# Attention scores of two heads by two query tiles in one visit of TensorE, with the third unit's own root and later copies of two units

## The chip, the cores and the metric

The kernel runs on one core of one Trainium2 chip. The metric is the device time of one execution in microseconds (us), from the first to the last instruction and what lies around them. Engines are named as the profile names them: PE is TensorE's matmul, PEld its weight load, DVE is VectorE, ACT is ScalarE, POOL is GpSimd and SP is the engine that issues the DMAs. PSUM is the memory of 8 banks into which PE writes and from which DVE and ACT read; one bank holds 512 f32 columns.

## The reference

`x` is 32 batch elements of 256 nodes with 128 features, `adj` one 256 by 256 matrix for all.

```
h = relu(layernorm(x))
x = x + gnn0(h, adj)      # two graph convolutions, then LSTMs over windows of 1 to 4 nodes
h = relu(layernorm(x))
x = x + gnn1(h, adj)

# gnn1, for 4 heads of 32 features
xp = L_norm @ h;  x1 = relu(layernorm(xp @ Wc + bc) * g1 + be1) + h
q, k, v = x1 @ Wq, x1 @ Wk, x1 @ Wv
scores = where(adj > 0, q k^T / sqrt(32), -1e9)
o = softmax(scores) @ v
x2 = layernorm(x1 + o @ Wo + bo) * g2 + be2
out = layernorm(x2 + gelu(x2 @ W1 + b1) @ W2 + b2) * g3 + be3
```

## The kernel before, in words

The program has four stages one after another: the first graph convolutions and the largest eigenvalue, the LSTM steps (until 374 us of the profiled execution), the attention part of `gnn1` (to about 748 us), and its MLP. The change touches the third.

In that stage the work is cut into 16 units of two batch elements, so a unit has 512 nodes or 4 tiles of 128 nodes (`UT = 4`). Each engine runs a list that is written out by hand: a function `body(unit, par, back, more)` for a unit, called by `walk`, which writes the first two and the last two units out and runs units 2 to 13 in a loop of two units. Engines meet only at semaphores, which the class `Count` numbers by unit. An engine's `body` mixes steps of neighbouring units: PE's weighs the last values of unit - 1 and makes `x1` transposed, q, k, v and the first two score steps of unit + 1, and the first product of unit + 2.

For one unit the chain is this. `make_u` (ACT) normalises X with `rstd` and `nmr`; `xp` and `conv` (PE, with a copy `xpT` by ACT between them) make the graph product and the product with Wc; DVE's `conv` adds the bias and writes `t1`; `moments_t1` takes its mean and variance (DVE); `rstd_of` takes the root (POOL); `normalise(0, ...)` writes `z1` (ACT); `scale` multiplies and adds two rows (POOL, two operations); `make_x1` writes `x1` (DVE); `turn_x1` transposes it (PE), ACT copies it to `x1T`, and `qkv` makes q, k and v (PE), each of which ACT copies as a high part and DVE as the rest.

The scores follow in four steps a unit. Step s fills two PSUM banks (0 and 1, or 2 and 3) with 4 pieces of 128 queries by 256 keys. Before the change a step is one query tile by four heads, in two halves: `score(unit, s, half)` puts the mask into one piece of each bank (a matmul of 256 columns with the identity) and adds three products of the split q and k for one head in each bank. A head's features are 32 rows of the array, so the two heads of a half stand in two groups of rows and run at once. Between the halves PE does other work. Behind the second half DVE takes the four maxima in one instruction (`row_max`), ACT the four exponentials (`exps`), PE transposes them (`turn_p`), ACT and DVE copy them as two f16 parts, PE weighs v (`weigh_v`), and DVE divides (`make_o`). A step may start when the exponentials of the step two before are done, since both use the same banks.

DVE's list sets the order of what it does for all this. In the loop it is: `row_max` of step 0, the copies of the former step 3, `moments_t1`, `row_max` of step 1, `make_o`, copies, `make_o`, `row_max` of step 2, copies, `make_x1`, `make_o`, `row_max` of step 3, `add_o` and its moments, the rests of q, k and v, `make_o`, copies, and `conv` of the unit after next. The next round begins with `row_max` of step 0.

At the start of the stage X still lacks the LSTM's result: PE turns the states of the units into banks 2 to 5 (`turn_h`), and DVE (`add_x`) or ACT and POOL (`copy_h`, then an addition) add them. The roots of units 0 and 1 are taken by POOL by themselves (`rstd_of_first`); all later units (`REST`) wait until the moments of all of X are there, for one root on ACT (`root_of_rest`), which needs a table load for the root and another one for the exponential after it.

## Time and profile before

| what | before |
|---|---|
| median of 3 runs | 832.6 us (831.25 to 833.31) |
| profiled execution | 828.86 us, of it a span of 827.0 us |
| PE busy in the span | 751.4 us (91%) |
| DVE, ACT, POOL busy | 669.4 us (81%), 625.6 us (76%), 322.1 us (39%) |
| mean granted TensorE clock | 0.969 of full speed |

Busy times are unions of an engine's instructions. The profiled execution was shorter than the median by 3.7 us; starts and durations in the rows below are its own.

### The profile page before, as it was taken

What the parts mean: (1) busy time and instruction counts of PE and PEld (TensorE: products, weight loads), DVE (VectorE), ACT (ScalarE), POOL (GpSimd) and SP (SyncE); (2) the same over time, 40 slices, a digit from 0 to 9 for tenths busy, and PEclk for the clock granted to TensorE, in tenths of its full rate; (3) what the DMA queues carried; (4) which work ended last, traced back from release to release, by engine and by line L of the source; (5) the groups of instructions that cost most, each with busy time, mean ns of one, the idle gap of its engine ahead of it and who ended that gap; (6) DMA issues with size and microseconds to landing.
All of it is one profiled execution on the core that took longest, in us unless ns stands there. A gap on an engine that the chain in (4) does not pass through costs nothing.

```text
span 827.0 us, 17754 instructions
## 1 busy us (share of the span) xinstructions
PE 751.4 (91%) x6105; PEld 544.2 (66%) x6105; DVE 669.4 (81%) x1567; ACT 625.6 (76%) x1246; POOL 322.1 (39%) x386
## 2 busy tenths in 40 slices
PE   4999987889999999986579999999999999998892
PEld 3999975644445444436357888888888887776562
DVE  6799886998888887877658888888888888885667
ACT  2787766997877777664378888888888888884774
POOL 5375870000000000006422455555555555544765
PEclk9999998999999999998779999999999999999997
DMA  8000000000000000001000000000000000000112
GB/s 326 19 2 1 1 1 0 1 1 0 1 1 1 1 0 1 1 0 59 1 1 2 2 2 1 0 0 0 0 0 0 0 0 0 1 2 2 39 65 101
DMA packets 6104, 13.16 MB, mean 16 GB/s; under 512 B 929, under 2 KB 2466, under 8 KB 5794
## 3 DMA queue, kind: packets, MB, share of 16 engines
q1 hardware_dynamic: 6050, 12.47, 4.1%
q8 instruction: 30, 0.49, 0.3%
q14 instruction: 24, 0.20, 0.1%
HBM read 8.28 MB, written 4.19 MB: 15 GB/s over the span
## 4 chain that ended last, share of the span: by engine, by line
PE 41%; ACT 4%; DVE 4%; POOL 3%; issue 2%; POOLq 0%; DVEq 0%; ACTq 0%
PE ps L1813 8%; PE ps L1824 7%; PE ps L1837 5%; PE ps L1748 3%; PE ps L1807 3%; PE ps L1761 3%; PE ps L1862 3%; PE ps L1786 2%; PE ps L1755 2%; PE ps L1788 2%; PE ps L1791 2%; PE ps L1779 2%; PE ps L1852 1%; ACT y L1447 1%; ACT z L1346 1%
## 5 line engine op out<-in xcount | busy, mean ns | idle before, releaser
L883 PE MATMUL ps<-room,W 128*128 128x512 f16 (+2 forms) x546 | 119.8, 370 | 4.0 <-ACT go_l L929 3.7
L1365 ACT ACTIVATE prob<-ps,negmax 128x256 f32<-128x256 f32 x256 | 100.8, 486 | 4.7 <-DVE negmax L1523 3.7
L1189 POOL MEMSET V<- 128x16 f16 x4 | 0.4, 202 | 248.8 <-issue 248.8
L883 PEld LDWEIGHTS ps<-room,W 128*128 128x128 f16 x546 | 52.6, 98 | 66.0 <-ACT go_l L929 9.0
L1523 DVE TENSOR_REDUCE negmax<-ps 128x4 f32<-128x1024 f32 x64 | 78.3, 1224 | 11.8 <-PE ps L1813 11.2
L1531 DVE TENSOR_TENSOR probT<-ps,probT 128x512 f16<-128x512 f32 x128 | 82.2, 683 | 6.0 <-ACT probT L1374 5.6
L1374 ACT ACTIVATE probT<-ps 128x512 f16<-128x512 f32 x128 | 69.3, 595 | 10.6 <-PE ps L1824 10.6
L929 ACT ACTIVATE l_room<-ps,bias,gate_unscale 128x512 f32<-128x512 f32 (+2 forms) x82 | 62.4, 761 | 19.4 <-PE ps L883 16.5
L1824 PE MATMUL ps<-ident,prob 128*128 128x128 f32 x512 | 69.1, 278 | 4.2 <-ACT prob L1365 4.1
L883 PE MATMUL ps<-hhi_l,W 128*128 128x512 f16 (+2 forms) x256 | 68.6, 370 | 0.0
L997 DVE SCALAR_TENSOR_TENSOR go_l<-go_l,gg_l 128x512 f32<-128x512 f32 (+2 forms) x66 | 44.5, 674 | 29.8 <-ACT gg_l L938 29.3
L1824 PEld LDWEIGHTS ps<-ident,prob 128*128 128x128 f32 x512 | 57.1, 142 | 9.3 <-ACT prob L1365 4.8
L1208 POOL TENSOR_TENSOR z<-z,l_room 128x512 f32<-128x512 f32 x32 | 40.8, 1275 | 48.0 <-ACT z L1346 48.0
L1196 POOL TENSOR_TENSOR ve<-mo,eps 128x4 f32<-128x4 f32 x32 | 6.5, 204 | 125.1 <-DVE mo L222 125.1
L1837 PEld LDWEIGHTS ps<-V,probT 128*128 128x128 f16 x1536 | 45.4, 96 | 10.3 <-DVE o_sb L1540 3.3
L1837 PE MATMUL ps<-V,probT 128*128 128x33 f16 x1536 | 49.2, 178 | 3.0 <-DVE o_sb L1540 3.0
L938 ACT ACTIVATE gg_l<-cell_l 128x512 f32<-128x512 f32 (+2 forms) x50 | 29.8, 617 | 28.2 <-DVE cell_l L990 28.2
L1807 PE MATMUL ps<-maskb,identb 128*128 128x256 bf16 x256 | 49.0, 273 | 0.6 <-issue 0.5
L1813 PE MATMUL ps<-k_hi,q_hi 32*128 32x256 f32 x256 | 49.4, 383 | 0.0
L429 POOL TENSOR_SCALAR room<-X,rstd,nmr 128x128 f32<-128x128 f32 x64 | 38.2, 612 | 19.4 <-DVE u_lo L506 18.5
L883 PEld LDWEIGHTS ps<-hhi_l,W 128*128 128x128 f16 x256 | 25.1, 98 | 27.8
L883 PE MATMUL ps<-hlo_l,W 128*128 128x512 f16 (+2 forms) x128 | 42.1, 370 | 0.0
(227 smaller groups left out, 2131.1 us busy)
## 6 DMA issues: line engine op xcount, KB each, us to landing
X<-in_x SPq DMA_DIRECT2D x8, 512.0 KB, 8.9
out<-res SPq DMA_DIRECT2D x15, 256.0 KB, 2.0
room<-in_Wih SPq DMA_DIRECT2D x1, 1024.0 KB, 12.0
room<-in_Whh SPq DMA_DIRECT2D x1, 1024.0 KB, 12.4
l_room<-in_rows SPq DMA_DIRECT2D x1, 576.0 KB, 3.3
adjT<-in_adjT SPq DMA_DIRECT2D x1, 256.0 KB, 2.7
adj_sb<-in_adj SPq DMA_DIRECT2D x1, 256.0 KB, 4.1
l_room<-in_W SPq DMA_DIRECT2D x2, 128.0 KB, 3.2
```

The costliest lines, as they stand in the source:

```text
L883: return nc.tensor.matmul(ps[:, 4 * L + g, 0:N], W[:, w, g * P:(g + 1) * P], v, start=start, stop=stop)
L929: a = nc.scalar.activation(buf[dst[g]][:, L, 0:N], ps[:, 4 * L + g, 0:N], ACT.Tanh if g == G else ACT.Sigmoid, scale=1.0 if p == 1 else ga ...
L997: nc.vector.scalar_tensor_tensor(v["h32"], v["go"], H_SCALE, v["tc"], ALU.mult, ALU.mult).then_inc(h_made[L].sem, 1)
L1208: nc.gpsimd.tensor_tensor(z[:], z[:], row(gain), ALU.mult).then_inc(zg_made[n].sem, 1)
L1365: last = nc.scalar.activation(prob[:, s % 2, h, :], scores(s)[:, h, :], ACT.Exp, bias=negmax[:, s % 2, h:h + 1])
L1374: nc.scalar.activation(hi.rearrange("p a b -> p (a b)"), ps[:, PS_T + half, :], ACT.Copy).then_inc(pT_hi.sem, 1)
L1523: nc.vector.tensor_reduce(negmax[:, s % 2, :], scores(s), AX.X, ALU.max, negate=True).then_inc(max_made.sem, 1)
L1531: nc.vector.tensor_tensor(lo, ps[:, PS_T + half, :], hi, ALU.subtract).then_inc(pT_lo.sem, 1)
L1807: nc.tensor.matmul(scores(s)[:, 2 * bank + half, :], identb[:], maskb[:, qt, :], start=True, stop=False)
L1813: last = nc.tensor.matmul(scores(s)[:, j, :], q[a][rows_h, s * P:(s + 1) * P], k_[c][rows_h, b * T:(b + 1) * T], start=False, stop=n == 2)
L1824: last = nc.tensor.transpose(ps[:, PS_T + half, at:at + P], prob[:, s % 2, j, k * P:(k + 1) * P], ident)
L1837: last = nc.tensor.matmul(ps[:, PS_O, h * (HD + 1):(h + 1) * (HD + 1)], probT[:, s % 2, a, 2 * j + k, :], V2[:, par, c, s // 2 * 2 + k, h, :],
```

## The change

Three things. First, a score step is now two heads by two query tiles, and one visit: `score(unit, s)` writes the mask of both query tiles with one matmul of 512 columns a bank, and then 12 products, 4 for each of the three pairs of parts, so that two heads (`head(s, j)`) meet two query tiles (`query(s, j)`). The semaphore between the halves (`s_half`) is gone. `weigh_v` and `make_o` follow the new order of the pieces. Second, unit 2 has a root of its own on POOL (`FIRST = 3`, `rstd_of_first(pool, 2)`), so its `make_u` no longer waits for the root of the rest, which now comes behind it on ACT. Third, the copies of units 13 and 14 move on ACT from ahead of unit 0's `turn_x1` to behind it, and PE's wait for the last of them moves to `turn_p` of unit 0.

```diff
-        REST = slice(2 * UT, TILES)
+        FIRST = 3
+        REST = slice(FIRST * UT, TILES)
...
-            def head(j):
+            def head(s, j):
-                return j // 2 + 2 * (j % 2)
+                return 2 * (s % 2) + j // 2
+            def query(s, j):
+                return s // 2 * 2 + j % 2
...
                     rstd_of_first(pool, 1)
                     add_x(3)
+                    rstd_of_first(pool, 2)
                     add_x(5)
...
                     def body(unit, par, back, more):          # ACT
                         turn_x1(unit, par)
+                        if not back:
+                            copy_h(13)
+                            copy_h(14)
...
-                        if not back:
-                            root_of_rest(act)
-                            act.wait_ge(stats, 8)
+                        if back == 1:
+                            act.wait_ge(stats, 8)
+                        if not back:
+                            act.wait_ge(ln0_rstd.sem, ln0_rstd.done(CHUNKS + 2))
                         if more > 1:
                             make_u(unit + 2, par)
+                        if not back:
+                            root_of_rest(act)
...
                         if not back:                          # DVE
+                            moments_x(13, True)
                             moments_x(14, True)
                             moments_of_rest(dve)
...
-                    moments_x(2, True)
+                    first_moments(2)
...
-                    def score(unit, s, half):
+                    def score(unit, s):                       # PE
...
-                        if half == 0:
-                            pe.wait_ge(exp_made.sem, exp_made.done(unit, s - 1))
-                        else:
-                            pe.wait_ge(s_half.sem, s_half.done(unit, s + 1))
-                        b, qt = divmod(s, 2)
+                        pe.wait_ge(exp_made.sem, exp_made.done(unit, s - 1))
+                        b = s // 2
                         for bank in range(2):
-                            nc.tensor.matmul(scores(s)[:, 2 * bank + half, :], identb[:], maskb[:, qt, :],
-                                             start=True, stop=False)
+                            nc.tensor.matmul(scores(s)[:, 2 * bank:2 * bank + 2, :].rearrange("p q c -> p (q c)"),
+                                             identb[:], maskb[:].rearrange("p q c -> p (q c)"), start=True, stop=False)
                         for n, (a, c) in enumerate(((0, 0), (0, 1), (1, 0))):
-                            for bank in range(2):
...
+                            for half in range(2):
+                                for bank in range(2):
...
-                        last.then_inc((s_half if half == 0 else s_mm).sem, 1)
+                        last.then_inc(s_mm.sem, 1)
...
                     def body(unit, par, back, more):          # PE
+                        if not back:
+                            pe.wait_ge(copied.sem, copied.done(rank(UNITS, False) - 1))
                         turn_p(unit, 0)
-                        score(unit, 2, 0)
+                        score(unit, 2)
...
                         if more:
-                            score(unit + 1, 0, 0)
+                            score(unit + 1, 0)
                         if more > 1:
                             pe.wait_ge(v_lo.sem, v_lo.done(unit + 1))
                             conv(unit + 2)
-                        if more:
-                            score(unit + 1, 0, 1)
                         turn_p(unit, 3)
                         if more:
-                            score(unit + 1, 1, 0)
+                            score(unit + 1, 1)
```

How the rows move on PE, in the loop, between the weighing of step 1 (`V,probT`) and the transposes of step 3 (`ident2,prob`). `maskb,identb` is the mask, the three rows under it are the products, `l1_room,xpT` is `conv` of the unit after next. Before:

```order
L1837 MATMUL ps<-V2,probT 128x33 x24
L1807 MATMUL ps<-maskb,identb 128x256 x2
L1813 MATMUL ps<-k_hi,q_hi 128x256 x2
L1813 MATMUL ps<-k_lo,q_hi 128x256 x2
L1813 MATMUL ps<-k_hi,q_lo 128x256 x2
L1755 MATMUL ps<-l1_room,xpT 128x128 x4
L1807 MATMUL ps<-maskb,identb 128x256 x2
```

And now (line numbers are those of the changed file):

```order
L1850 MATMUL ps<-V2,probT 128x33 x24
L1817 MATMUL ps<-maskb,identb 128x512 x2
L1825 MATMUL ps<-k_hi,q_hi 128x256 x4
L1825 MATMUL ps<-k_lo,q_hi 128x256 x4
L1825 MATMUL ps<-k_hi,q_lo 128x256 x4
L1768 MATMUL ps<-l1_room,xpT 128x128 x4
L1837 MATMUL ps<-ident2,prob 128x128 x4
```

The second half of step 0 stood behind `conv` and stands ahead of it now, as part of the one visit. In the same way the second half of step 2 moves ahead of `xp` and `weigh_v` of step 3, that of step 3 ahead of `weigh_v` of step 0, and that of step 1 ahead of `weigh_v` of step 2.

The start of the stage on ACT, from the copy of `xpT` of unit 1 to the first exponentials of unit 0; `hid` is the room that `copy_h` writes, `u` is `make_u` of unit 2, and `std` the root of the rest. Before:

```order
L1324 ACTIVATE xpT<-ps 128x512
L1411 ACTIVATE hid<-ps 128x512 x2
L1324 ACTIVATE x1T<-ps 128x512
L1352 ACTIVATE q_hi<-ps 128x512
L1354 ACTIVATE k_hi<-ps 128x512
L1357 ACTIVATE V<-ps,v_scale 128x16x32
L189 ACT_TABLE_LOAD
L189 ACTIVATE std<-var 128x56
L1317 ACTIVATE u<-X,nmr,rstd 128x128 x4
L1365 ACT_TABLE_LOAD
```

Now:

```order
L1329 ACTIVATE xpT<-ps 128x512
L1329 ACTIVATE x1T<-ps 128x512
L1386 ACTIVATE hid<-ps 128x512 x2
L1357 ACTIVATE q_hi<-ps 128x512
L1359 ACTIVATE k_hi<-ps 128x512
L1362 ACTIVATE V<-ps,v_scale 128x16x32
L1322 ACTIVATE u<-X,nmr,rstd 128x128 x4
L190 ACT_TABLE_LOAD
L190 ACTIVATE std<-var 128x52
L1370 ACT_TABLE_LOAD
```

`x1T` stands ahead of the two copies, and `u` ahead of the two table loads and the root. On POOL the three operations of unit 2's root stand behind the third addition to X and ahead of the four for units 5, 6, 7 and 9.

## Rows read from the trace of the kernel before

**Rows 1.** Stretch and its length; busy PE, PEld, DVE, ACT, POOL; clock; DMA.

```profile
448.00:718.00 270.00, 269.46 (x3118) 215.81 (x3118) 240.38 (x598) 239.68 (x556) 148.53 (x167) 1.00 0.00 0
```

**Rows 2.** Timeline of PE over half a score step: start, us, instruction.

```profile
568.97 0.38 PE L1807 MATMUL ps<-maskb,identb 128*128 128x256 bf16 x2
569.28 0.38 PE L1813 MATMUL ps<-k_hi,q_hi 32*128 32x256 f32 x2
569.50 0.28 PE L1813 MATMUL ps<-k_lo,q_hi 32*128 32x256 f32 x2
569.62 0.28 PE L1813 MATMUL ps<-k_hi,q_lo 32*128 32x256 f32 x2
569.82 0.33 PE L1824 MATMUL ps<-ident,prob 128*128 128x128 f32 x1
```

**Rows 3.** Timeline of PE in the LSTM stage, matmuls of 512 columns.

```profile
365.40 1.03 PE L883 MATMUL ps<-hhi_l,W 128*128 128x512 f16 x4
366.26 0.59 PE L883 MATMUL ps<-hlo_l,W 128*128 128x512 f16 x2
```

**Rows 4.** Timeline of DVE through part of one unit of the loop.

```profile
572.73 0.69 DVE L1503 SCALAR_TENSOR_TENSOR x<-z,u 128x512 f32<-128x512 f32 x1 [0.30 <-POOL z L1210]
...
581.19 0.69 DVE L1492 TENSOR_TENSOR t<-ps,l_room 128x512 f32<-128x512 f32 x1
582.05 1.23 DVE L1523 TENSOR_REDUCE negmax<-ps 128x4 f32<-128x1024 f32 x1 [0.17 <-PE ps L1813]
583.19 1.28 DVE L1531 TENSOR_TENSOR probT<-ps,probT 128x512 f16<-128x512 f32 x2
...
585.28 0.34 DVE L214 TENSOR_TENSOR mo<-bn 128x4 f32<-128x4 f32 x1
...
586.18 1.23 DVE L1523 TENSOR_REDUCE negmax<-ps 128x4 f32<-128x1024 f32 x1
```

**Rows 5.** Timeline of PE in the same unit, `conv`.

```profile
580.00 1.16 PE L1755 MATMUL ps<-l_room,xpT 128*128 128x128 f32 x8
```

**Rows 6.** Timeline of POOL in the same unit, `keep_x1`.

```profile
584.32 1.29 POOL L1215 TENSOR_TENSOR x1b<-x,l_room 128x512 f32<-128x512 f32 x1
```

**Rows 7.** Timeline of DVE, the maxima of steps 0 and 1 of unit 2.

```profile
457.11 1.23 DVE L1523 TENSOR_REDUCE negmax<-ps 128x4 f32<-128x1024 f32 x1 [0.17 <-PE ps L1813]
...
461.06 1.23 DVE L1523 TENSOR_REDUCE negmax<-ps 128x4 f32<-128x1024 f32 x1
```

**Rows 8.** Timeline of DVE: unit 1's maximum of step 1, unit 2's x1.

```profile
440.57 1.23 DVE L1523 TENSOR_REDUCE negmax<-ps 128x4 f32<-128x1024 f32 x1
...
447.83 0.69 DVE L1503 SCALAR_TENSOR_TENSOR x<-z,u 128x512 f32<-128x512 f32 x1 [0.45 <-POOL z L1210]
```

**Rows 9.** The chain that ended last (start, us, engine, line), at unit 15's x1.

```profile
718.10 0.70 DVE x L1503
...
718.94 0.63 PE ps L1761 x4
```

**Rows 10.** Timeline of POOL at the stage's start: root of unit 1, next addition.

```profile
383.14 0.20 POOL L249 TENSOR_TENSOR var<-mo,eps 128x4 f32<-128x4 f32 x1
...
384.67 2.52 POOL L1246 TENSOR_TENSOR X<-hid,X 128x512 f32<-128x512 f32 x2
```

**Rows 11.** Timeline of DVE at the start: moments of unit 6, maximum of unit 0.

```profile
388.77 0.87 DVE L1607 BATCH_NORM_STATS2 bn<-X 128x6 f32<-128x128 f32 x4 [0.53 <-POOL X L1246]
...
412.26 1.22 DVE L1523 TENSOR_REDUCE negmax<-ps 128x4 f32<-128x1024 f32 x1
```

**Rows 12.** Timeline of PE at the start: unit 0's x1 transposed.

```profile
398.99 1.09 PE L1761 MATMUL ps<-ident,x 128*128 128x128 f32 x4 [5.23 <-DVE x L1503]
```

**Rows 13.** Timeline of ACT at the start.

```profile
402.00 0.59 ACT L1324 ACTIVATE x1T<-ps 128x512 f32<-128x512 f32 x1
...
411.12 0.25 ACT L189 ACTIVATE std<-var 128x56 f32<-128x56 f32 x1 [1.65 <-DVE var L185]
...
414.04 1.28 ACT L1365 ACT_TABLE_LOAD   x1
```

More of the change, by code:

```diff
@@ L1075, in build @@
             v_lo = count("v_lo")
-            s_half = count("s_half", UT)
             s_mm = count("s_mm", UT)
@@ L1375, in turn_p, with copy_h @@
                                                  ACT.Copy).then_inc(pT_hi.sem, 1)
+                    def copy_h(unit):
+                        n = rank(unit, False)
+                        act.wait_ge(h_turned.sem, h_turned.done(unit))
+                        act.wait_ge(x_summed.sem, x_summed.done(n - 2))
+                        nc.scalar.activation(turned[:, n % 2, :, :], bank_tiles(unit), ACT.Copy,
+                                             scale=1.0 / H_SCALE).then_inc(copied.sem, 1)
                     def body(unit, par, back, more):
                         turn_x1(unit, par)
+                        if not back:
+                            copy_h(13)
+                            copy_h(14)
                         if back:
@@ L1385, in body @@
                             normalise(1, unit - 2, y2, z2)
+                        if back == 1:
+                            act.wait_ge(stats, 8)
+                        if not back:
+                            act.wait_ge(ln0_rstd.sem, ln0_rstd.done(CHUNKS + 2))
+                        if more > 1:
+                            make_u(unit + 2, par)
                         if not back:
                             root_of_rest(act)
-                            act.wait_ge(stats, 8)
-                        if more > 1:
-                            make_u(unit + 2, par)
                         if back:
@@ L1405, in body @@
                         exps(unit, 2)
-                    def copy_h(unit):
-                        n = rank(unit, False)
-                        act.wait_ge(h_turned.sem, h_turned.done(unit))
-                        act.wait_ge(x_summed.sem, x_summed.done(n - 2))
-                        nc.scalar.activation(turned[:, n % 2, :, :], bank_tiles(unit), ACT.Copy,
-                                             scale=1.0 / H_SCALE).then_inc(copied.sem, 1)
                     copy_h(1)
@@ L1724, in _ @@
                 def _(pe):
-                    for c in (s_half, xp_mm, wc_mm, x1T_mm, q_mm, k_mm, v_mm, s_mm, pT_mm, o_mm, oT_mm, wo_mm, x2T_mm,
+                    for c in (xp_mm, wc_mm, x1T_mm, q_mm, k_mm, v_mm, s_mm, pT_mm, o_mm, oT_mm, wo_mm, x2T_mm,
                               hid_mm, m_mm):
@@ L1806, in score @@
                         for bank in range(2):
-                            nc.tensor.matmul(scores(s)[:, 2 * bank + half, :], identb[:], maskb[:, qt, :],
-                                             start=True, stop=False)
+                            nc.tensor.matmul(scores(s)[:, 2 * bank:2 * bank + 2, :].rearrange("p q c -> p (q c)"),
+                                             identb[:], maskb[:].rearrange("p q c -> p (q c)"), start=True, stop=False)
                         for n, (a, c) in enumerate(((0, 0), (0, 1), (1, 0))):
-                            for bank in range(2):
-                                j = 2 * bank + half
-                                rows_h = slice(head(j) * HD, (head(j) + 1) * HD)
-                                last = nc.tensor.matmul(scores(s)[:, j, :], q[a][rows_h, s * P:(s + 1) * P],
-                                                        k_[c][rows_h, b * T:(b + 1) * T], start=False, stop=n == 2)
@@ L1815, in score @@
-                        last.then_inc((s_half if half == 0 else s_mm).sem, 1)
+                            for half in range(2):
+                                for bank in range(2):
+                                    j = 2 * bank + half
+                                    rows_h = slice(head(s, j) * HD, (head(s, j) + 1) * HD)
+                                    tile = query(s, j)
+                                    last = nc.tensor.matmul(scores(s)[:, j, :], q[a][rows_h, tile * P:(tile + 1) * P],
+                                                            k_[c][rows_h, b * T:(b + 1) * T], start=False,
+                                                            stop=(n, half) == (2, 1))
@@ L1833, in weigh_v @@
                                 pe.wait_ge(pT_lo.sem, pT_lo.done(unit, 2 * s + j // 2 + 1))
-                            h = head(j)
+                            h = head(s, j)
                             for k in range(2):
                                 for n, (a, c) in enumerate(((0, 0), (0, 1), (1, 0))):
-                                    last = nc.tensor.matmul(ps[:, PS_O, h * (HD + 1):(h + 1) * (HD + 1)],
+                                    last = nc.tensor.matmul(ps[:, PS_O, j * (HD + 1):(j + 1) * (HD + 1)],
                                                             probT[:, s % 2, a, 2 * j + k, :],
@@ L1878, in body @@
                             weigh_v(unit - 1, 1 - par, 3)
-                        score(unit, 2, 1)
                         turn_p(unit, 1)
@@ L1890, in body @@
                             turn_o(unit - 1)
-                        score(unit, 3, 0)
+                        score(unit, 3)
                         if back:
@@ L1894, in body @@
                         weigh_v(unit, par, 0)
-                        score(unit, 3, 1)
                         if more:
```

27 lines of the change are left out of this document (12 added, 15 removed).

## The prediction

> **What bounds the kernel now.** I read the busy times by stretch first. In the stretch of the steady units PE is busy for 269.46 of 270.00 us at the full clock, DVE and ACT for 240 each [rows 1]. So PE looks like the bound, and whatever takes PE work out of a unit looks like a gain. A busy share does not say how far the gain goes, though, so I then followed one unit on DVE's timeline, which all other engines pass through, and looked for waits that are short now and that would end last with a faster PE.
>
> There is one. DVE's `make_x1` waits for POOL: 0.30 us in one unit, 0.45 in another [rows 4, 8], and at unit 15 PE itself waits for that x1: it starts 718.94 − 718.10 = 0.84 after x1 does, which is x1's 0.70 and a hand-over of 0.14 [rows 9]. What stands behind the wait is a ring through four engines: maximum of step 1 (DVE), exponentials and `normalise` (ACT), two operations of `scale` (POOL), x1 (DVE), then on PE `turn_x1`, the out-projection, q, k, v, `turn_p`, `weigh_v`, step 0 of the new unit and `conv`, then t1, maximum of step 0, copies, moments of t1 (DVE), and the next maximum of step 1. From unit 2's x1 at 447.83 to unit 15's at 718.10 there are 13 turns, (718.10 − 447.83) / 13 = 20.79 us each [rows 8, 9]. That is a unit's period now.
>
> **What a visit costs PE.** A half takes 569.82 − 568.97 = 0.85 us: 0.31 until the products start, 0.22 from the first pair to the second, 0.12 from there to the third, 0.20 until the next work [rows 2]. The products go in pairs, one head in each bank, so the merged visit has six pairs: three more steps of 0.12, or 0.35. Its masks have 512 columns; such a matmul takes (366.26 − 365.40) / 4 = 0.215 [rows 3], half of it for the second 256 columns, so two masks add 0.22. A visit is 0.85 + 0.35 + 0.22 = 1.42 against 1.71 for two halves. Four steps give PE 4 × (1.71 − 1.42) = 1.16 us a unit, 18 over 16 units. The fewer ways in and out of the 32-row products are in this sum. Not in the rows is a visit of six pairs: below, it cannot be under 0.43 of masks with 0.12 for each pair and the 0.20 at the end, 1.35; above, with every pair at the first step's 0.22, it is 1.42 + 4 × 0.10 = 1.82. I take 1.42, since the third pair, with the same rows of the array as the second, already steps by 0.12 [rows 2].
>
> At this place the Trainium skill speaks against the change: in "TensorE: Matmul & The Clock Gate", section "Part 3: Packing small matmuls — row/col tiling", it says that a weight load overlaps running matmuls only when the group of rows differs. The merged visit sends six pairs through the same two groups; by that rule each pair would step by 0.22, and the visit would be 1.82. The step of 0.12 in the trace is against it, so this stays a rival.
>
> **The ring with the merged visit.** The whole of step 0 now stands ahead of `conv`. From x1 to t1 there were 581.19 − 572.73 = 8.46 us [rows 4], PE at work all the time and `conv` ending just before t1 [rows 5]. One half visit stood in this; now it is a whole one, 0.57 more: 9.03. Behind t1, DVE no longer waits for the second half (0.17 before), so the maximum follows after t1's 0.69 less the 0.08 by which neighbours on DVE overlap (583.19 comes 1.14 after 582.05, the instruction takes 1.23): 0.61 [rows 4]. From maximum 0 to maximum 1: 586.18 − 582.05 = 4.13 there [rows 4], 461.06 − 457.11 = 3.95 in unit 2 [rows 7]. The difference is one small DVE operation of 0.34 us that ends at 585.62 with POOL's addition at 584.32 + 1.29 = 585.61 [rows 4, 6]; in the new order it starts later beside that addition, so I take 3.95. From maximum 1 to the next x1: 447.83 − 440.57 = 7.26, tight, as x1 waits for POOL there [rows 8]. Sum: 9.03 + 0.61 + 3.95 + 7.26 = 20.85 us, against 20.79 now.
>
> So PE's 1.16 us do not shorten the unit: they turn into a wait of about a microsecond a unit, most of it ahead of `turn_x1`. Before, PE's own 20.8 and a ring of 20.85 − 0.57 + 0.25 (the maximum came 0.86 after t1 and not 0.61) = 20.5 stood side by side; the change takes from PE and gives to the ring. Over 13 turns: +0.06 × 13 = +0.8. Bounds: the visit at 1.35 gives −0.07 a turn, at 1.82 +0.40; the 4.13 would add 0.18.
>
> **The start of the stage.** POOL takes a root of its own for unit 2 ahead of four additions, 384.67 − 383.14 = 1.53 us by unit 1's root [rows 10]. DVE's moments of unit 6 wait for the second of these additions already (0.53), and unit 0's t1 is queued behind those moments on DVE [rows 11], so x1 of unit 0 comes up to 1.5 later; POOL has some idle time on the way, and I take 1.25. But `x1T` then follows the transposes at once: they end at 398.99 + 1.09 = 400.08, and the copy started only at 402.00, behind the two copies in ACT's list [rows 12, 13]. So `x1T` starts at 400.08 + 1.25 = 401.3, 0.7 earlier. Of these 0.7 I keep 0.4 up to v, near the middle of nothing and all. DVE then has one more set of moments (unit 13, 0.87 by the row of unit 6 [rows 11]) ahead of the moments of the rest: the root of the rest comes at 411.12 − 0.4 + 0.87 = 411.6, and the maximum behind it at 412.26 + 0.47 = 412.7, done at 414.0 [rows 11, 13]. The table load after the root ends by 411.6 + 0.25 + 1.28 = 413.1 [rows 13]. `make_u` of unit 2 is no longer between the root and the exponentials, so these start at 414.0; before, they started behind the load, at 414.04 + 1.28 = 415.3 [rows 13]. Gain 1.3. Unit 1 passes the first merged step 0 ahead of `conv`: +0.57, less the 0.25 behind t1 that is gone. The start gives 1.0. Bounds: 2.2 (nothing later), and nothing at all if x1 is 1.5 later and none of the rest comes.
>
> At the end of the stage I put nothing: the two last units have less PE work, and `weigh_v` now stands behind a whole visit. The DMAs are not touched.
>
> **Sum.** −1.0 + 0.8 = −0.2 us on the profiled execution: 828.86 to 828.7. That execution was 3.7 below the median of the runs, so on the median 832.6 becomes 832.4. A change under 0.3%, 2.5 us, can hardly be told from none here.
>
> **Rivals.**
> - PE's saving comes through: the ring has room that the rows hide, and 1.16 × 13 + 1.0 = 16 us go, 816.5. For it: PE is at 100%. Against it: x1 waits for POOL in every row shown, and PE for x1. Chance 0.08.
> - It comes through in part: with PE often idle the ring's other links run 0.25 shorter a turn than beside a full PE: −3.3 + 0.8 − 1.0, 829.1 or a little less. Chance 0.19.
> - Slower, as pairs with the same rows don't overlap: the visit at 1.82, ring +0.40 a turn, 5.2 more: 837.6. It decides from a step of 0.16 a pair on, where the ring has 0.2 more a turn. Against it: the 0.12 of the third pair. Chance 0.08.
> - Slower, as the wait of DVE for POOL stays (+0.18 a turn) and the visit is 0.1 longer than its rows: 0.28 × 13 = 3.6 more, 836.0. Chance 0.13.
> - My case, the ring takes it: 830 to 835, chance 0.52.
>
> **Numbers.** Faster 0.08 + 0.19 = 0.27, same 0.52, slower 0.08 + 0.13 = 0.21. From 826 to 837 my case, the partial gain and the second slower one are held, about 0.8.
>
> **What the profile after would show.** Right: visits of about 1.42; PE busy some 1 us less a unit, idle ahead of the transposes of x1 with DVE's x1 as the releaser, and x1 waiting for POOL; periods of 20.8; first exponentials about 1.3 earlier. Wrong: periods near 19.7 with PE full (first rival), steps of 0.2 between pairs (third), small moments of 0.3 in every unit (fourth), or a start that comes no earlier.

## The result, and the profile of the changed kernel

The changed kernel takes 833.68 us in the median of 20 runs (831.67 to 835.93), the kernel before 831.08 us in 20 runs beside it (828.73 to 833.31). The ratio is 1.0028, with an interval of 1.0018 to 1.0038: a loss of 2.6 us where the prediction had a gain of 0.2. It is inside the range and, just, inside the 0.3% that the prediction could hardly tell from none, but it is clear of zero and has the other sign.

The profiled execution took 831.67 us, its span is 829.9 against 827.0. The difference of 2.9 us can be cut at two instructions of DVE, which are on the ring. In DVE's timeline, x1 of unit 2:

```profile
446.64 0.69 DVE L1512 SCALAR_TENSOR_TENSOR x<-z,u 128x512 f32<-128x512 f32 x1 [0.60 <-POOL z L1214]
```

and x1 of unit 15:

```profile
719.25 0.69 DVE L1512 SCALAR_TENSOR_TENSOR x<-z,u 128x512 f32<-128x512 f32 x1 [0.94 <-POOL z L1214]
```

| part | before | after | difference | forecast |
|---|---|---|---|---|
| up to x1 of unit 2 | 447.83 | 446.64 | -1.19 | -1.0 |
| 13 turns of the loop | 270.27 (20.79 each) | 272.61 (20.97 each) | +2.34 | +0.8 |
| from x1 of unit 15 to the end of the span | 108.90 | 110.65 | +1.75 | 0 |

Times are in us; the values of before are those of [rows 8, 9]. The start came as forecast in this execution. The loop lost three times what was forecast, and the end, at which nothing was put, lost most of the rest.

**PE's share.** The stretch of the steady units, to be held against [rows 1]; columns as there:

```profile
448.00:718.00 270.00, 258.27 (x2949) 205.84 (x2988) 234.14 (x595) 238.91 (x551) 147.69 (x167) 1.00 0.00 0
```

PE was busy for 269.46 / 270.00 of a turn of 20.79, which is 20.75 us; now it is busy for 258.27 / 270.00 of 20.97, which is 20.06. That is 0.69 us less a unit, and the time is longer all the same. The visit itself is what was forecast. PE's timeline over the visit of step 1, the merged answer to [rows 2]:

```profile
582.43 0.59 PE L1817 MATMUL ps<-maskb,identb 128*128 128x512 bf16 x2
582.96 0.50 PE L1825 MATMUL ps<-k_hi,q_hi 32*128 32x256 f32 x4
583.30 0.40 PE L1825 MATMUL ps<-k_lo,q_hi 32*128 32x256 f32 x4
583.53 0.40 PE L1825 MATMUL ps<-k_hi,q_lo 32*128 32x256 f32 x4
583.87 0.77 PE L1850 MATMUL ps<-V,probT 128*128 128x33 f16 x24
```

583.87 − 582.43 = 1.44 from visit to next work (forecast 1.42). From the second group of products to the third, two pairs take 583.53 − 583.30 = 0.23, so a pair steps by 0.12 also where it has the same rows as the pair before it.

**The ring.** DVE's timeline through a unit, to be held against [rows 4]:

```profile
572.60 0.69 DVE L1512 SCALAR_TENSOR_TENSOR x<-z,u 128x512 f32<-128x512 f32 x1 [0.51 <-POOL z L1214]
...
581.76 0.69 DVE L1501 TENSOR_TENSOR t<-ps,l_room 128x512 f32<-128x512 f32 x1 [0.73 <-PE ps L1768]
582.37 1.22 DVE L1532 TENSOR_REDUCE negmax<-ps 128x4 f32<-128x1024 f32 x1
583.50 1.28 DVE L1540 TENSOR_TENSOR probT<-ps,probT 128x512 f16<-128x512 f32 x2
...
585.59 0.17 DVE L215 TENSOR_TENSOR mo<-bn 128x4 f32<-128x4 f32 x1
...
586.30 1.23 DVE L1532 TENSOR_REDUCE negmax<-ps 128x4 f32<-128x1024 f32 x1
```

From x1 to t1 it is now 581.76 − 572.60 = 9.16 (forecast 9.03, before 8.46), from t1 to the maximum 0.61 (0.61), to the next maximum 3.93 (3.95). DVE waits for PE ahead of t1 (0.73, none before): the link that the forecast named. The small operation of the moments takes 0.17, not 0.34, as forecast. What is too long is the way from x1 to t1, by 0.13.

The loop is written out for two units, and its units come in two kinds. The unit of [rows 4] is of the faster kind: 20.62 from its x1 to the next. In the kernel before, DVE's timeline of the unit ahead of it, of the other kind:

```profile
551.65 0.69 DVE L1503 SCALAR_TENSOR_TENSOR x<-z,u 128x512 f32<-128x512 f32 x1
...
560.36 0.69 DVE L1492 TENSOR_TENSOR t<-ps,l_room 128x512 f32<-128x512 f32 x1
```

This x1 does not wait for POOL, nor does another of its kind; the rows that the prediction read are all of units in which it does. PE was still at the half visit ahead of the transposes: these began at 552.70, 1.05 behind x1 and not 0.84, t1 stands 8.71 behind x1, and the turn took 572.73 − 551.65 = 21.08. In the changed kernel x1 waits for POOL in both kinds, t1 stands 9.15 or 9.16 behind it, and the same two turns take 21.14 and 20.89. So the faster kind lost 0.27 and the other only 0.06, as PE is no longer late there.

**Where the 0.13 is.** PE's timeline behind x1 of the same unit in the changed kernel:

```profile
573.43 0.63 PE L1774 MATMUL ps<-ident,x 128*128 128x128 f32 x4 [0.51 <-DVE x L1512]
573.90 1.11 PE L1792 MATMUL ps<-l_room,oT 128*128 128x128 f32 x8
...
574.94 1.12 PE L1799 MATMUL ps<-x1T,l_room 128*128 128x512 f32 x2
575.90 1.02 PE L1801 MATMUL ps<-x1T,l_room 128*128 128x512 f32 x2
```

and q and k in the kernel before, whose x1 starts at 572.73 [rows 4]:

```profile
574.98 1.04 PE L1786 MATMUL ps<-x1T,l_room 128*128 128x512 f32 x2
575.87 0.59 PE L1788 MATMUL ps<-x1T,l_room 128*128 128x512 f32 x1
```

The transposes begin 573.43 − 572.60 = 0.83 after x1, as in [rows 9], and PE does wait there, as forecast. But k's first matmul stands 575.90 − 572.60 = 3.30 behind x1 after the change and 575.87 − 572.73 = 3.14 before it: 0.16 are lost between the out-projection and k. The instructions there differ, and that could have been read ahead of the run. PE's order before:

```
L1779 MATMUL ps<-l_room,oT 128x128 x3
L1786 MATMUL ps<-x1T,l_room 128x512 [waits exp_made,x1T_out]
```

and after:

```
L1792 MATMUL ps<-l_room,oT 128x128 x3
L1798 REGISTER_ALU [waits x1T_out]
L1799 MATMUL ps<-x1T,l_room 128x512 [waits exp_made]
```

The count for which q waits on the exponentials depends on the unit, so it is made in a register. Before, that operation is not here: an operation of the same kind stands ahead of the wait for `s_half` in step 2, whose count (four times the unit, plus three) is the same number. In the built program both waits name one register. With `s_half` gone it is made at its next use, and that is behind the wait for `x1T`, on the ring. That the place costs the time is tried below.

**The end.** PE's timeline behind x1 of unit 15 in the changed kernel:

```profile
720.09 1.09 PE L1774 MATMUL ps<-ident,x 128*128 128x128 f32 x4 [1.49 <-DVE x L1512]
720.97 1.92 PE L1792 MATMUL ps<-l_room,oT 128*128 128x128 f32 x8
722.67 1.41 PE L1799 MATMUL ps<-x1T,l_room 128*128 128x512 f32 x2
```

and the stretches around it, columns as in [rows 1]:

```profile
717.00:720.00 3.00, 1.59 (x36) 1.35 (x36) 2.04 (x4) 2.42 (x6) 2.14 (x2) 1.00 0.00 0
720.00:723.40 3.40, 3.31 (x13) 2.96 (x14) 1.94 (x4) 2.06 (x5) 0.00 (x0) 0.50 0.00 0
```

Ahead of the transposes PE stands idle for 1.49 us (the last half visit filled part of that place before), and behind it the granted clock is at 0.50, the lower of its two levels (1.2 GHz), for 3.4 us. The out-projection takes 722.67 − 720.97 = 1.70, and q comes 3.42 behind x1. At the whole clock the same unit has 0.96 and 2.20 (e4 below, 723.44 − 722.48 and 723.44 − 721.24). In the kernel before, PE waited for less, and the clock stayed whole (PE's timeline, then the stretch behind it):

```profile
718.94 0.63 PE L1761 MATMUL ps<-ident,x 128*128 128x128 f32 x4 [0.98 <-DVE x L1503]
719.00:722.40 3.40, 3.40 (x19) 2.38 (x20) 3.17 (x10) 2.62 (x7) 0.00 (x0) 1.00 0.02 5
```

**The start.** ACT's timeline, which answers to [rows 13]:

```profile
401.25 0.60 ACT L1329 ACTIVATE x1T<-ps 128x512 f32<-128x512 f32 x1 [4.25 <-PE ps L1774]
...
411.23 0.25 ACT L190 ACTIVATE std<-var 128x52 f32<-128x52 f32 x1 [0.87 <-DVE var L186]
...
413.59 1.57 ACT L1370 ACTIVATE prob<-ps,negmax 128x256 f32<-128x256 f32 x4 [0.82 <-DVE negmax L1532]
```

and DVE's, which answers to [rows 11]:

```profile
412.34 1.22 DVE L1532 TENSOR_REDUCE negmax<-ps 128x4 f32<-128x1024 f32 x1
```

`x1T` at 401.25 (forecast 401.3), the root of the rest at 411.23 (411.6), the maximum at 412.34 (412.7), the first exponentials at 413.59 (414.0; 415.3 before): each within 0.4.

### The profile page after: what moved, and what is told of

It is laid out like the page before. It is cut to its first block, busy times and chain, and to the rows that moved or that the text cites. A ratio compares the mean times of both kernels' runs of the same rounds, so it can differ in the third digit from the quotient of the medians.

```text
span 829.9 us, 17448 instructions
## 1 busy us (share of the span) xinstructions
PE 740.2 (89%) x5930; PEld 535.0 (64%) x5977; DVE 665.7 (80%) x1573; ACT 626.7 (76%) x1246; POOL 323.6 (39%) x389
## 4 chain that ended last, share of the span: by engine, by line
PE 21%; DVE 12%; ACT 8%; POOL 7%; issue 6%; DVEq 0%; ACTq 0%; POOLq 0%
DVE negmax L1532 3%; ACT z L1351 3%; PE ps L1875 3%; POOL z L1212 2%; ACT prob L1370 2%; POOL z L1214 2%; PE ps L1799 2%; PE ps L1825 2%; PE ps L1768 2%; DVE probT L1540 2%; PE ps L1792 2%; PE ps L1837 2%; PE ps L1801 2%; DVE bn L1493 2%; PE ps L1804 2%
## 5 line engine op out<-in xcount | busy, mean ns | idle before, releaser
L1875 PEld LDWEIGHTS ps<-l_room,hid 128*128 128x128 f32 x256 | 33.5, 209 | 12.0 <-ACT hid L1447 8.4
L884 PE MATMUL ps<-Hhi,WX 128*128 128x512 f32 x96 | 32.7, 411 | 8.2 <-ACTq L106 4.3
```

Of the source, the lines that this page charges most:

```text
L884: return nc.tensor.matmul(ps[:, 4 * L + g, 0:N], W[:, w, g * P:(g + 1) * P], v, start=start, stop=stop)
L1875: last = nc.tensor.matmul(ps[:, 4 + s, k * P:(k + 1) * P], hid[:, s, j, k * P:(k + 1) * P], W2[:, j, :], start=j == 0, stop=j == 1)
```

## The experiments

Each kernel was timed beside the kernel before; the ratio is to that. The LSTM stage, which no kernel here touches, ends some 3 us apart from one execution to another: its last product with the gate starts at 371.03 in the profile of before, 370.89 after, and between 370.56 and 373.76 in the other executions. So spans of single executions are not compared; the table gives the parts behind x1 of unit 2, and for the start the time from that product to x1 of unit 2 (before 76.80, after 75.75). "Period" is the mean turn between the x1 of units 2 and 15, "end" the time from the x1 of unit 15 to the end of the span; all in us.

| run | start | period | end | ratio and interval |
|---|---|---|---|---|
| before | 76.80 | 20.79 | 108.90 | |
| changed kernel | 75.75 | 20.97 | 110.65 | 1.0028 (1.0018 to 1.0038) |
| e1, scores alone | 76.25 | 20.96 | 108.72 | 1.0019 (1.0007 to 1.0030) |
| e2, order of waits | 75.87 | 20.86 | 108.89 | 0.9997 (0.9982 to 1.0012) |
| e3, step 0 in halves | 75.67 | 20.67 | 110.49 | 0.9974 (0.9961 to 0.9986) |
| e4, transposes in the wait | 75.88 | 20.96 | 107.56 | 0.9997 (0.9983 to 1.0011) |
| e5, changed kernel again | 76.77 | 20.96 | 110.52 | 1.0034 (1.0018 to 1.0050) |
| e6, maximum and moments first | 75.23 | 23.16 | 110.37 | 1.0380 (1.0357 to 1.0403) |
| e7, start alone | 76.05 | 20.79 | 109.18 | 0.9996 (0.9979 to 1.0013) |
| e8, e2 + e4 + e6 | 75.16 | 23.47 | 109.60 | 1.0393 (1.0371 to 1.0416) |
| e9, maximum first | 75.04 | 20.61 | 109.36 | 0.9966 (0.9948 to 0.9985) |
| e10, e2 + e3 + e4 | 76.61 | 20.66 | 108.64 | 0.9956 (0.9937 to 0.9975) |
| e11, e10 + late sums moved | 76.65 | 20.55 | 108.94 | 0.9937 (0.9913 to 0.9961) |
| e12, e9 + e2 + e4 + late sums | 75.22 | 20.41 | 108.74 | 0.9923 (0.9899 to 0.9947) |

**e1, the merged visits alone** (the start as before):

```diff
-                    rstd_of_first(pool, 2)
-                        if not back:
-                            copy_h(13)
-                            copy_h(14)
```

> The kernel before with the merged score visits alone; its start is the one of before (no root of its own for unit 2, copies of units 13 and 14 where they were). Theory A, the whole change is three separate sums (start -1.2, loop +2.3, end +1.75, read as differences of the two traces): this kernel has the loop and the end but not the start's gain, so it is 4 us slower than before, 1.0050, with periods of 20.97 and the first x1 of unit 2 within 0.4 of 447.8. Rival B, the parts hang together (the loop is slow because the start shifted the units against each other): the loop runs at 20.8 here, and the kernel is within 1 us of before.

The loop is as theory A has it, 20.96: the loss there belongs to the visits and not to the start. The sum is not: 1.0019 where 1.0050 stood. The end has no loss in this execution (108.72; the clock stays whole though PE waits for 1.48 us in the same place), and the start is 0.55 shorter than before. So the loop's part stands by itself; the start and the end do not. Their half-speed stretches lie elsewhere in this execution (one more at the start, from about 386 to 390 us, and none behind x1 of unit 15), which may be what moves them.

**e2, the two waits ahead of q exchanged:**

```diff
-                        pe.wait_ge(x1T_out.sem, x1T_out.done(unit))
                         pe.wait_ge(exp_made.sem, exp_made.done(unit - 1, 3))
+                        pe.wait_ge(x1T_out.sem, x1T_out.done(unit))
```

(a second wait for `x1T_out` that stood ahead of the call goes too).

> The changed kernel with the two waits ahead of q exchanged on PE: the one for the exponentials first, so that the register operation that makes its count stands ahead of the wait for the copy of x1 and not behind it. Theory A, a ring through four engines sets the period, and this register operation is in it: q's second matmul comes 0.17 earlier after x1 (2.70 and not 2.87), t1 0.14 earlier, the period goes from 20.97 to 20.83, and 13 turns give 1.8 us: 831.9 where the changed kernel has 833.7 and before 831.1 (1.0009). Rival B, the period is set elsewhere (DVE and ACT by their own work): q comes earlier, some engine waits 0.14 longer behind it, the period stays at 20.97.

PE's timeline of this kernel behind unit 8's x1:

```profile
576.10 1.09 PE L1799 MATMUL ps<-x1T,l_room 128*128 128x512 f32 x2
577.03 1.02 PE L1801 MATMUL ps<-x1T,l_room 128*128 128x512 f32 x2
```

and DVE's:

```profile
573.85 0.69 DVE L1512 SCALAR_TENSOR_TENSOR x<-z,u 128x512 f32<-128x512 f32 x1 [0.50 <-POOL z L1214]
...
582.89 0.69 DVE L1501 TENSOR_TENSOR t<-ps,l_room 128x512 f32<-128x512 f32 x1 [0.65 <-PE ps L1768]
```

k stands 577.03 − 573.85 = 3.18 behind x1 (3.30 without the edit), t1 at 9.04 (9.16), the period is 20.86, the forecast's 20.85. Theory A, with 0.12 a turn of the expected 0.14. One register operation behind a wait on the ring, with the doubled wait that stood on it, cost 0.115 × 13 = 1.5 us. Rival B is out: nothing else took the time up. The ratio gains more than that against the changed kernel (0.9997 for 1.0028, some 2.6 us), which fits the end: behind x1 of unit 15 this profile has no fall of the clock.

**e3, step 0 alone in halves:**

```diff
                         if more:
-                            score(unit + 1, 0)
+                            score0(unit + 1, 0)
                         if more > 1:
                             pe.wait_ge(v_lo.sem, v_lo.done(unit + 1))
                             conv(unit + 2)
+                        if more:
+                            score0(unit + 1, 1)
```

> The changed kernel with the visit of step 0 alone cut into two halves again, one ahead of conv and one behind it; the other three visits of a unit stay merged. Theory A, the ring: one half leaves the way from x1 to t1 (-0.57), the maximum of step 0 waits for the second half behind t1 (+0.25), the period falls by 0.3 to 20.65, though PE has 0.29 more work in a unit; 13 turns give 4.2 us, 829.5 or 0.998 of before. Rival B, the period is set by DVE's and ACT's own work: 20.97 stays, and 833.7 with it. Rival C, PE's work sets it: 0.29 more a turn, 837.

DVE's timeline of this kernel:

```profile
572.62 0.69 DVE L1513 SCALAR_TENSOR_TENSOR x<-z,u 128x512 f32<-128x512 f32 x1 [0.35 <-POOL z L1215]
...
581.22 0.69 DVE L1502 TENSOR_TENSOR t<-ps,l_room 128x512 f32<-128x512 f32 x1 [0.17 <-PE ps L1769]
582.08 1.23 DVE L1533 TENSOR_REDUCE negmax<-ps 128x4 f32<-128x1024 f32 x1 [0.17 <-PE ps L1846]
```

x1 to t1 8.60, t1 to the maximum 0.86, period 20.67 and 0.9974: theory A to 0.02 in the period. PE has more work and the kernel is faster, which excludes rival C; rival B is out as well. It is the whole visit ahead of `conv` that costs.

**e4, PE kept busy in the wait ahead of unit 15:**

```diff
+                            if more == 1:
+                                for _ in range(12):
+                                    nc.tensor.transpose(ps[:, PS_G, 0:P], ident, ident)
                             turn_x1(unit + 1)
```

> The changed kernel with 12 transposes more on PE (of the identity, into a bank that the next work overwrites, 0.11 us each by the rows of the others) in the wait ahead of the transposes of x1 of unit 15. Theory A, the end of the stage loses 1.4 us because PE stands idle there for 1.65 us and the granted clock falls to its half for 3.4 us behind it: with 1.3 us of the wait filled the clock stays, q of unit 15 comes 2.3 after x1 and not 3.4, and the time falls by 1.4 us to 832.3. Rival B, the clock falls there whatever PE does in this wait (it is due to the whole stretch): no gain, 833.7; rival C, the extra work comes late itself and the wait grows by some tenths: 834.

PE's timeline of this kernel ahead of unit 15 (x1 at 721.24):

```profile
720.43 1.51 PE L1918 MATMUL ps<-ident 128*128 128x128 f32 x12
722.48 1.08 PE L1792 MATMUL ps<-l_room,oT 128*128 128x128 f32 x8
723.44 1.10 PE L1799 MATMUL ps<-x1T,l_room 128*128 128x512 f32 x2
```

and the stretch behind it, columns as in [rows 1]:

```profile
722.00:725.40 3.40, 3.40 (x18) 2.41 (x19) 3.17 (x10) 2.48 (x6) 0.00 (x0) 1.00 0.00 0
```

The clock stays whole, the out-projection takes 0.96 again, and the end is 107.56: 3.1 less than in the changed kernel, twice what was expected, since the next half-speed stretch, some 30 us later, is missing too. The transposes alone do not give that second gain: e10, e11 and e12 have them and that stretch too, and an end of 108.64 to 108.94. Taken alone this would not decide, as e1 and e2 have no fall either without any filling. Of the executions profiled with PE's wait unfilled and the loop near 21 us, the changed kernel, e3 and e5 have the fall, e1, e2 and e9 have not; with the wait filled, e4, e10, e11 and e12 have none. These ten executions fit an idle wait that makes the fall possible, but do not prove it; and what decides where PE stands idle is not shown. What the fall costs is shown: ends of 110.49 to 110.65 with it (the changed kernel, e3, e5) against 108.72 and 108.89 (e1, e2).

**e5, the changed kernel again** (no edit).

> The changed kernel itself, once more, beside the others on this chip. If the result stands (start -1.0, loop +2.3, end +1.4 to +1.7 by the clock), it is 2.3 us slower than before, 1.0028 (1.0018 to 1.0038). If the fall of the granted clock ahead of unit 15 is only in some executions, those without it are 1.4 us shorter and their mean clock is 0.971 and not 0.969.

The stretch behind unit 15's x1 (722.98) in this execution:

```profile
724.40:727.90 3.50, 3.50 (x12) 2.42 (x11) 2.59 (x9) 2.31 (x6) 0.00 (x0) 0.51 0.00 0
```

The result stands, loop and end with it, and none of the 12 timed executions has a mean clock of 0.971. The start does not stand: 76.77, with a half-speed stretch (0.51) from 386.6 to 390.0 that neither the profile of before nor that of after has there. The gain of 1.0 at the start can be lost to the clock. In fact e1, which has the start of before and a further stretch at the same place, has 76.25, while e5, e10 and e11, which have the changed start and that stretch, have 76.61 to 76.77: in these single executions no gain is left.

**e6, the maximum of step 0 ahead of t1, and the moments of t1 ahead of the copies of step 3** (DVE):

```diff
                             row_max(unit - 1, 0)
+                            conv(unit)
+                        moments_t1(unit)
                         if back > 1:
                             turn_p(unit - 2, 3)
-                        moments_t1(unit)
...
-                        if more:
-                            conv(unit + 1)
```

> The changed kernel with another order on DVE: the maximum of step 0 first, then t1 and its moments, then the two copies of step 3; before, t1 stood first and the maximum behind it, the moments last. Theory A, the ring: with the whole of step 0 ahead of conv its scores are there 1.2 us before t1 can start, so the maximum goes into the 0.73 us in which DVE waits and beside conv; step 1's maximum starts 0.73 earlier after x1 (12.98 and not 13.71), of which ACT's own chain (copies of step 0, then the exponentials) lets 0.5 through: period 20.97 to 20.5, 13 turns 6.4 us, 0.9955 of before. Rival B, t1 is the link that counts and comes 0.6 later: the normalisation waits for its moments, period 21.2, 3 us slower than the changed kernel. Rival C, DVE's and ACT's work sets the period: 20.97 stays.

All three theories fall; it is 3.8% slower. The maximum did come early (8.34 behind x1), but then, on DVE:

```profile
575.35 0.87 DVE L1493 BATCH_NORM_STATS2 bn<-t 128x6 f32<-128x128 f32 x4
576.26 0.55 DVE L215 TENSOR_TENSOR mo<-bn 128x4 f32<-128x4 f32 x1
...
576.81 1.24 DVE L217 TENSOR_TENSOR mo<-bn 128x4 f32<-128x4 f32 x1
```

with POOL's timeline beside it:

```profile
575.50 1.29 POOL L1214 TENSOR_TENSOR x<-z,l_room 128x512 f32<-128x512 f32 x1
576.73 1.30 POOL L1219 TENSOR_TENSOR x1b<-x,l_room 128x512 f32<-128x512 f32 x1
```

An operation on four columns that takes 0.17 elsewhere takes 0.55 and 1.24, and both times it ends with POOL's addition (576.81 beside 576.79, 578.05 beside 578.03). Behind it the copies of step 3 come late, and on PE the transposes of step 0 wait for these:

```profile
579.20 1.73 PE L1836 MATMUL ps<-ident,prob 128*128 128x128 f32 x8 [1.52 <-DVE probT L1540]
```

Behind this wait the clock falls inside the loop (0.54 from 579.20 to 582.60; these eight transposes take 1.52 to the next work, 0.87 in the changed kernel). Over the loop, from 448 to 749, the mean granted clock is 0.94, so part of the loss is the clock's.

**e7, the start alone** (score visits in halves, the rest of the change as it is; the diff is that of the change without the visits).

> The kernel before with the start's part of the change alone: the third root of its own and the later copies, score visits in halves. Theory A, three separate sums: unit 2's x1 comes 1.0 earlier after the end of the LSTM stage (75.8 us behind its last product with the gate, 76.8 before), the loop keeps 20.79 and the end its 106.7: 829.4, or 0.9988 of before. Rival B, the start's gain needs the merged step 0 (one visit less between conv and the next work): x1 of unit 2 at 76.8, no difference. Rival C, the later copies hold up PE's first steps: slower by up to 1.

x1 of unit 2 is 0.75 nearer to the LSTM stage, the loop and the end are those of before to 0.3. That is theory A, somewhat smaller; the time, 0.9996 (0.9979 to 1.0013), holds both A's 0.9988 and no change and decides nothing.

**e8, e2, e4 and e6 together.**

> The changed kernel with the exchanged waits ahead of q, the maximum ahead of t1, and the 12 transposes in the wait ahead of unit 15. Theory A: 20.5 less the 0.11 of the register operation makes a period of 20.4, 13 turns give 7.5 us against 20.97, the end 1.4 to 2.7: 824 us, 0.992 of before, if no other engine binds first (PE's own work is near 19.5 us a unit, DVE's and ACT's near 18.6). Rival B: t1 binds, 20.97 or more, and only the end's 1.4 us are left: 832.

It has the same order on DVE as e6 and falls with it: 1.0393.

**e9, as e6, with the moments left behind the copies of step 3:**

```diff
                             row_max(unit - 1, 0)
+                            conv(unit)
                         if back > 1:
                             turn_p(unit - 2, 3)
                         moments_t1(unit)
```

> The changed kernel with the maximum of step 0 ahead of t1 on DVE, as two runs ago, but the moments of t1 left behind the copies of step 3. Theory A, two things made the run with the moments first 32 us slower: PE's transposes of step 0 waited for the copies of step 3, which stood behind the moments, and DVE's three small operations of the moments ran into POOL's additions (0.55 and 1.24 us where they take 0.16). With the moments behind the copies the first is gone and the small operations come at 12.7 after x1, where POOL's last addition ends at 12.87: the maximum of step 1 at 13.4 to 13.5 where the changed kernel has 13.71, the period 20.7 to 20.8, 3 us less than the changed kernel or 0.9995 to 1.0005 of before. Rival B, the late t1 itself was the cause: t1 at 9.5 and the period over 21.5 here too.

20.61 a turn, better than either expectation. DVE's timeline of a unit whose x1 starts at 572.39:

```profile
581.87 0.68 DVE L1501 TENSOR_TENSOR t<-ps,l_room 128x512 f32<-128x512 f32 x1
...
585.84 1.23 DVE L1532 TENSOR_REDUCE negmax<-ps 128x4 f32<-128x1024 f32 x1
```

The maximum of step 1 stands 585.84 − 572.39 = 13.45 behind x1 as expected, and x1 follows it by 7.18 in every unit, where the changed kernel alternates between 7.18 and 7.34. So t1, which is as late as in e6 (9.48 behind x1), was not the link as such (rival B is out): the order in which DVE serves t1 and the maximum is, together with what follows. The edit takes away both costs of e6 at once, the late copies and the wait for POOL; their shares stay open.

**e10, e2 + e3 + e4.**

> The changed kernel with three edits: step 0 in halves, the two waits ahead of q exchanged, the 12 transposes ahead of unit 15. Theory A: the ring's terms add up, 20.67 less 0.11 is a period of 20.56, 2.9 us less over 13 turns than before, start -0.5 to -1.0, end -1.4 against before: 5 us less, 0.994. Rival B, one of the gains covers another (a link beside the ring binds at 20.67): 0.9955 or more.

Rival B: 20.66, no better than e3's 20.67, though k comes as early as in e2. DVE has t1 0.13 earlier, and loses it again to POOL. DVE's timeline of this kernel:

```profile
586.67 0.31 DVE L215 TENSOR_TENSOR mo<-bn 128x4 f32<-128x4 f32 x1
```

and POOL's:

```profile
585.66 1.30 POOL L1220 TENSOR_TENSOR x1b<-x,l_room 128x512 f32<-128x512 f32 x1
```

The first small operation takes 0.31 and ends at 586.98, POOL's addition at 586.96. It is the wait of [rows 4, 6], back as soon as t1 comes earlier.

**e11, e10 with POOL's late sums (two additions) moved:**

```diff
-                        if back > 1:
-                            make_late_sums(unit - 2)
                         if back:
                             make_x2(unit - 1)
...
                             rstd_of(0, unit + 2)
+                        if back:
+                            make_late_sums(unit - 1)
```

> The kernel of the run before it with one edit more, on POOL: the two additions of make_late_sums stand behind the root of t1, where POOL waits 2.8 us a unit, and not ahead of make_x2. Theory A, POOL's block of five additions no longer reaches to 12.87 after x1 but to 12.4, and x2 comes 0.45 earlier; the ring itself is not touched, since the moments come behind it already: period 20.56 as without it, within 0.002 of that run. Rival B, the moments still wait for POOL: 0.1 to 0.2 a turn less, 2 us. Rival C, the additions now stand beside DVE's work of the second half of the unit and stop it: slower by 0.2 a turn or more.

The same operation on DVE, one unit of this kernel:

```profile
585.97 0.17 DVE L215 TENSOR_TENSOR mo<-bn 128x4 f32<-128x4 f32 x1
```

Rival B here: the small operation is back at 0.17, the period falls by 0.11 to 20.55. Theory A had overlooked that e10 would meet POOL.

**e12, whole visits, maximum first, waits exchanged, late sums moved, transposes in the wait.**

> The changed kernel with whole visits, the maximum of step 0 ahead of t1, the moments behind the copies of step 3, the waits exchanged, the late sums behind the root of t1 and the 12 transposes. Theory A: with the additions moved nothing holds the moments up, step 1's maximum starts 12.9 to 13.1 after x1, ACT's chain lets 0.5 of the 0.7 through, the waits give 0.11: period 20.4 to 20.5, and against before 4 to 5 us in the loop, 1 at the start, 1.4 at the end: 0.992. Rival B, the additions only move the block: period 20.7 or more, 0.996.

x1 of unit 2 on DVE's timeline of this kernel:

```profile
446.08 0.69 DVE L1511 SCALAR_TENSOR_TENSOR x<-z,u 128x512 f32<-128x512 f32 x1 [0.21 <-POOL z L1214]
```

x1 of unit 15:

```profile
711.36 0.69 DVE L1511 SCALAR_TENSOR_TENSOR x<-z,u 128x512 f32<-128x512 f32 x1 [0.95 <-POOL z L1214]
```

and the stretch of the steady units, columns as in [rows 1]:

```profile
448.00:711.00 263.00, 256.69 (x2966) 206.21 (x3004) 232.73 (x595) 236.75 (x554) 150.90 (x169) 1.00 0.00 0
```

(711.36 − 446.08) / 13 = 20.41 a turn, 823.21 us, 0.9923: theory A, and faster than both kernels. The interval, 0.9899 to 0.9947, is clear of the kernel before and of the changed one (1.0018 to 1.0038). PE is busy for 256.69 of 263 us.

## Why the prediction was wrong, point by point

**What bounds.** Right: a ring through four engines, not PE's full share. PE lost 0.69 us of work a unit and the period grew; e3 gave PE work back and gained. The size of PE's saving was missed, 0.69 for 1.16 by the busy times, though the visits themselves give 4 × (1.71 − 1.44) = 1.08; where the rest goes is open. And "a ring of 20.5" beside a full PE was too simple a picture of before: in one kind of unit PE was ready for x1 (a turn of 20.62), in the other it came late (21.08).

**The visit.** Right: 1.44 for 1.42. The rule of the Trainium skill that was weighed ("TensorE: Matmul & The Clock Gate", "Part 3: Packing small matmuls — row/col tiling") would have made it 1.82; the trace differs from it here, as pairs on the same rows step by 0.12.

**The ring's sum, 20.85.** This is the first step that failed, in its first term: "One half visit stood in this; now it is a whole one, 0.57 more: 9.03". The 0.57 is right, but the way from x1 to t1 was taken as otherwise unchanged, and with the halves went the count of `s_half`, so that one register operation moved behind the wait for `x1T`: 9.16. e2 takes it out and has 20.86. That the 8.46 came from the faster kind of unit did no harm here, since with the whole visit both kinds have the same way from x1 to t1 (9.03 and 9.04 in e2). The other terms hold: 0.61, 3.93 to 4.03 (3.95), 7.18 to 7.34 (7.26). The fourth rival had a slower loop too, but by the wait for POOL, which did go away (0.17), and by a longer visit, which did not come.

**Against before.** The forecast set 20.85 against 20.79. The loop's measured loss of 0.18 a turn is 0.06 as forecast and 0.12 from the register operation: 0.8 and 1.5 us of the 2.34.

**The start, −1.0.** Right in size in the profiled execution (−1.19, or −1.05 from the LSTM stage) and in each of its stations, to 0.4. That the size came out so well is in part luck: e7 shows 0.75 of it without the visits, e5 next to nothing, and the kernels with the changed start spread from 75.04 to 76.77.

**The end, "I put nothing".** The second step that failed. Taking the last half visit out of that place leaves PE idle for 1.49 us ahead of x1 of unit 15 where it was idle for 0.98, and in this execution the clock falls behind it: +1.75. Without the fall (e1, e2) the end is 108.72 and 108.89, the 108.90 of before, so that the zero itself was right for the work and wrong for the clock. Of the 20 timed executions of the changed kernel 19 have the mean clock of the profiled one, 0.969, where e2 has 0.971 in 10 of 12. That fits a fall in nearly all of them and does not prove it, as the profiled execution of before has 0.969 without this fall.

**The sum.** −1.19 + 2.34 + 1.75 = +2.90 on the profiled executions, +2.60 on the medians, for −0.2. The ring was the one named; two costs were missed, the register operation on it, which stood in PE's order, and the clock behind PE's wait at the end.

What stays open: why the clock falls behind the same idle wait in some profiled executions and not in others, and why in e4 the next half-speed stretch was gone too. No run separates these.

## What to carry to other kernels

When an edit removes a semaphore, read the order of instructions around the waits that are on the critical ring, register operations too: a count may have been made for another wait, and it is now made where it hurts. Work taken from an engine that is busy for 100% of a stretch is not a gain until the ring it stands in has been walked; then ask which of its links may be exchanged (here the maximum ahead of t1) and what the next link does, one step further than the gain. And where a change leaves TensorE idle, the work behind that wait has to be priced at both levels of its clock.

## What the runs showed of the hardware

- A small DVE operation with two operands in SBUF waits for POOL's running addition to end: 0.55 and 1.24 us (e6), 0.31 (e10), 0.17 with POOL idle (e11), while DVE's statistics, which read one operand, go on beside POOL (0.87 for four of them in e6 as elsewhere). The Trainium skill has a rule for this in "SBUF — State Buffer", section "Who interferes with whom": a DVE instruction with two SBUF inputs contends with a GpSimd instruction that reads SBUF, as they share a pair of ports that one of them locks for itself. The ends that coincide to 0.02 us agree with it.
- One register operation between a wait and a matmul cost 0.12 us a turn on PE (k 3.30 behind x1 in the changed kernel, 3.18 in e2); with the operation ahead of the wait, t1 stands 9.03 and 9.04 behind x1, which is the forecast made without it.
- 1.48 or 1.49 us of idle PE ahead of unit 15 were followed by 3.4 us at the lower level of the clock (0.50) in three profiled executions (the changed kernel, e3, e5) and by none in three others (e1, e2, e9).
